# Nine attention transfers per tile, GpSimd folding the squares, cross attention row by row, and a new order of the stages

## The chip, the core and the metric

One core of a Trainium2 chip runs the whole program. The engines are TensorE (PE, its weight loads PEld), VectorE (DVE), ScalarE (ACT), GpSimd (POOL) and SyncE (SP), which here only issues transfers. The metric is the device time of one execution in microseconds.

## The reference

A gated block on x of 4 batch rows x 512 tokens x 128 channels, all in float32. First a cross attention to 32 context tokens per row, then a six-layer local transformer, each added through the tanh of a gate:

```python
x = x + tanh(g_xattn) * xattn(layernorm(x), ctx)        # softmax over 32 context tokens
y = layernorm(x)
for l in range(6):                                      # 16 heads of 64
    t = shift_tokens(y)                                 # half of the channels, one token back
    q, k, v = split(t @ Wqkv[l])
    q, k = l2norm(q) * qs[l], l2norm(k) * ks[l]         # norm over the 64 of a head
    q, k = rotary(q, scale), rotary(k, 1 / scale)
    y = y + local_attention(q, k, v) @ Wo[l]            # window 32: own window and the one before
    y = y + (a * gelu(gate)) @ W2[l] + b2[l]            # a, gate of layernorm(shift(y)) @ W1[l] + b1[l]
x = x + tanh(g_ffn) * y
```

## The kernel before

The token axis is cut into tiles of 128 tokens, four per row, 16 per layer, 96 in all (`G` = 24 pairs of layer and row, `UN` = 4). After a prologue (norm of x, cross attention, second norm, rotary tables by `scale_tables` on GpSimd) every engine runs the same software pipeline: step n executes, in an order written out by hand at the end of its `step`, stages of different tiles. `do(at, 3, score)` is the score of tile n - 3; `do_row(at, 10, turn_back)` runs once per row, for its first tile. `LAST` extra steps drain the pipeline. Engines only meet at semaphores: the order on an engine is fixed, and a stage that waits holds up all that stands behind it.

The way of one tile: SyncE stages its activations in xstage (`stage_tile`, L331). TensorE makes q and k in four 512-column pieces, alternating between the two PSUM banks px0 and px1 (`project_qk`, L605). ScalarE squares each piece into sq (`square`, L464); VectorE multiplies it by the cosine and sine tables into t1 and t2 (`rope_cos` L885, `rope_sin` L900) and sums the squares per head (`sum_squares` L870), `floor_squares`, then ScalarE's `take_root`, VectorE's `invert_root` and GpSimd's `refine_norms` give the inverse norms. GpSimd adds t1 and t2 (`add_parts` L1050) and multiplies by the norm (`over_norm` L1057). `turn` (L619) transposes through the same px banks, ScalarE copies (`copy_turned`), `project_v` (L625) uses px once more, `copy_v` copies to vb. `score` (L640) adds onto masks that ScalarE laid in PSUM (`lay_mask`). `row_max` (L853), `subtract_max` (L862), `exps` (L488, with its table load), `sum_exp`, `invert_sum` and GpSimd's `probabilities` (L1078) form the softmax; `turn_p` (L849) transposes 32x32 blocks into pd, one instruction for the own window, one for the window before.

From pd, SyncE spreads p over partitions with seven transfers of 64 KB (`spread_p`, L345: pT, own and before windows), and for tiles that are not the first of a row four of 16 KB (`spread_edge`, L363: pE) and four of 32 KB (`stack_v`, L373: the last 32 tokens' v of the previous tile, vE). `stack_v` waits for the previous tile's `weigh`, as does `spread_p`. `weigh_edge` (L656) and `weigh` (L662) make the output of the heads, `copy_weighed` copies to oT. Per row: `out_proj` (L685), `add_y1`, `turn_back` (L693), `stats`, `mean_var`, `add_eps`, GpSimd's `invert_deviation`, `norm`, `turn_xn`, `scale_xn`, `ffn_gate`, `gelu`, `ffn_in`, `gate_u`, `ffn_out` (L727), `add_y2`. The order at the end of the loop of TensorE:

```python
do(at, 3, turn, 1) ... do(at, 3, turn, 2) ... do(at, 3, turn, 3) ...
do(at, 3, project_v, 0); do(at, 3, project_v, 1); do_row(at, 10, turn_back) ...
do(at, 0, project_qk, 0); do(at, 0, project_qk, 1); do(at, 3, score) ...
do(at, 0, project_qk, 2) ... do(at, 0, project_qk, 3); do(at, 5, weigh_edge)
do_row(at, 9, out_proj, 1); do(at, 5, weigh); do(at, 2, turn, 0)
```

The prologue: VectorE takes statistics of all 16 tiles (`norm16`, L798), GpSimd raises them to -1/2 in one instruction (L1024, L1043), VectorE normalizes (L806). The softmax of the cross attention ends with a multiplication into px (L830). Meanwhile GpSimd computes the six layers' tables (L1030, L1035). All 16 tiles of y0 are transposed and copied before SyncE stages the first tile. At the end TensorE turns the four rows back, VectorE adds them to x1 (L1014) and SyncE stores them.

Of the kernel before, what the change touches and what calls it, by code (L numbers as in the profile page):

```python
# [19 lines left out]
P = 128  # L20
# [23 lines left out]
def build(nc, x, ctx_in, g_xattn, g_ffn, Wq, bq, Wk, bk, Wv, bv, Wqkv, q_scale, k_scale, Wo, ln_g, ln_b,  # L44
# [19 lines left out]
    with ExitStack() as ctx:  # L64
# [13 lines left out]
        M = [bank("pm0"), bank("pm1")]  # L78

# [15 lines left out]
        x1 = sb("x1", [P, NT, D])  # L95
# [17 lines left out]
        pd = sb("pd", [P, 2, H, WIN])  # L113
        pT = sb("pT", [P, QW, H, WIN])
        pE = sb("pE", [P, 2, 2, QW, WIN])
        vE = sb("vE", [P, 2, 2, DH])
# [15 lines left out]
        ropeb = ex[:, :, :].rearrange("p h j -> p (h j)").rearrange("p (u k d) -> p u k d", u=UN, k=4)  # L132
        early_o = oT[:, :, :].rearrange("p h t -> p (h t)")
# [4 lines left out]
        early = sq[:, 0:10 * NT]  # L138
# [19 lines left out]
        xw_in, const_in, rope_in = sem("xw_in"), sem("const_in"), sem("rope_in")  # L158
# [13 lines left out]
        y_back = sem("y_back")  # L172

# [5 lines left out]
        ss_set = sem("ss_set")  # L179
        floor_set = sem("floor_set")  # L180
# [18 lines left out]
        pE_in, vE_in = sem("pE_in"), sem("vE_in")  # L199
# [39 lines left out]
        LAST = 15  # L239

        def run(eng, step):

            for g in range(GL):
                for u in range(UN):
                    step(Pos(g, u))
            with eng.Fori(GL, G) as g:
                for u in range(UN):
                    step(Pos(g, u))
            for k in range(LAST):
                step(Pos(G + k // UN, k % UN))  # L250

# [27 lines left out]
        def _(sp):  # L279
# [7 lines left out]
            sp.dma_start(bvb, bv.partition_broadcast(P)).then_inc(xw_in, 16)  # L287
            sp.dma_start(bqk[:, 0:1], bq.unsqueeze(1)).then_inc(xw_in, 16)
            sp.dma_start(bqk[:, 1:2], bk.unsqueeze(1)).then_inc(xw_in, 16)
            sp.dma_start(gates[:, 0:1], g_xattn.partition_broadcast(P)).then_inc(xw_in, 16)  # L290
            sp.dma_start(gates[:, 1:2], g_ffn.partition_broadcast(P)).then_inc(xw_in, 16)
            sp.dma_start(maskf[:, :, :], masks).then_inc(const_in, 16)
# [27 lines left out]
            sp.wait_ge(y0_copied, 2 * B)  # L320

            def step(n):
                def stage_tile(m):


                    if m >= NT:
                        sp.wait_ge(xst_set, 2 * (m // UN - B + 1))
                    if m >= UN:
                        sp.wait_ge(v_done, 2 * (m - UN + 1))
# [3 lines left out]
                def spread_p(v):  # L333

                    if v == 0:
                        sp.wait_ge(pT_zero, 2)
                    sp.wait_ge(pd_set, 2 * (v + 1))
                    if v >= 1:  # L340
                        sp.wait_ge(weighed, 4 * v)
                    for w in range(QW):
                        for before in range(2):
                            if w - before >= 0:
                                sp.dma_start(pT[(w - before) * WIN:(w - before + 1) * WIN, w, :, :],  # L345
                                             pd[w * WIN:(w + 1) * WIN, 1 - before, :, :]).then_inc(pT_in, 16)
# [5 lines left out]
                def spread_edge(v):  # L352


                    if v % UN:
                        if v == 1:
                            sp.wait_ge(pT_zero, 2)
                        sp.wait_ge(pd_set, 2 * (v + 1))
                        if v > 1:
                            sp.wait_ge(edge_done, 4 * edges_until(v - 1))  # L360
                        heads = pd[0:WIN, 0, :, :].rearrange("p (a b k) i -> p a b k i", a=2, b=2)
                        for k in range(QW):
                            sp.dma_start(pE[k * WIN:(k + 1) * WIN, :, :, k, :], heads[:, :, :, k, :]).then_inc(pE_in, 16)  # L363

                def stack_v(v):


                    if v % UN:
                        sp.wait_ge(v_copied, 2 * v)
                        sp.wait_ge(weighed, 4 * v)  # L370
# [53 lines left out]
        def _(act):  # L424
# [25 lines left out]
            def step(at):  # L450
# [83 lines left out]
                do(at, 1, take_root)  # L534
                do(at, 0, square, 3)

            run(act, step)


        @block.tensor  # L540
# [622 lines left out]
```

## Time and profile before

| | |
|---|---|
| median of 3 runs | 1684.41 us (1684.19 to 1688.16) |
| the profiled execution: own time, span | 1687.34 us, 1685.5 us |
| busy: PE, DVE, ACT, POOL | 91%, 86%, 70%, 67% of the span |
| mean granted clock of TensorE | 0.972 |
| 16 DMA engines busy | 20.9% for the queue that SyncE fills |

The span runs from the first to the last instruction; the own time is 1.8 us longer. Busy shares are means over a front of about 58 us (cross attention), a long steady part in which every step does the same stages, and an end in which the pipeline drains.

### The profile page before, as it was taken

To read this page: it belongs to the slowest core of one execution; us is meant where nothing else is said; L and a number is where in the kernel's file an instruction comes from. 1 tells how busy PE (TensorE), PEld (TensorE's weight loads), DVE (VectorE), ACT (ScalarE), POOL (GpSimd) and SP (SyncE) were. 2 spreads that over 40 slices of the span, in tenths; PEclk is the share of its full clock that TensorE was granted. 3 is DMA by queue.
4 is the path that set the end of the run, shared out by engine and by line. 5 is a ranking of instruction groups with operands and counts; after the bars stand their busy time and mean duration, and the time that the engine had idled before them with its cause. 6 is when DMAs were issued, how large, how long until landed. Compare 5 with 4: busy or idle time off the path is not lost.

```text
span 1685.5 us, 54080 instructions
## 1 busy us (share of the span) xinstructions
PE 1537.1 (91%) x19782; PEld 890.5 (53%) x19782; DVE 1449.2 (86%) x2549; ACT 1186.1 (70%) x1865; POOL 1132.3 (67%) x932
## 2 busy tenths in 40 slices
PE   4478999999999999999999999999999999999956
PEld 3134555555555555555555555555555555555533
DVE  5578788999999999999999999999999999999633
ACT  2257687787787787787787787787787787787620
POOL 5367676776767777767677677777777677676510
PEclk8699999999999999999999999999999999999978
DMA  4001221211222112232121231121231121221120
GB/s 121 6 16 42 61 68 36 48 43 43 74 71 45 42 41 45 70 75 45 38 45 44 61 85 44 35 50 42 60 82 45 37 52 38 50 63 38 39 46 25
DMA packets 132035, 84.72 MB, mean 50 GB/s; under 512 B 60798, under 2 KB 104956, under 8 KB 131964
## 3 DMA queue, kind: packets, MB, share of 16 engines
q1 hardware_dynamic: 131964, 83.81, 20.9%
q8 instruction: 40, 0.66, 0.2%
q14 instruction: 31, 0.25, 0.1%
HBM read 18.18 MB, written 1.05 MB: 11 GB/s over the span
## 4 chain that ended last, share of the span: by engine, by line
PE 31%; DVE 20%; issue 11%; SPq 10%; ACT 3%; POOL 2%; DMA 2%; DVEq 1%; ACTq 0%; POOLq 0%
PE px L605 7%; PE po L662 5%; PE px L619 4%; SPq L345 4%; DVE t L900 4%; DVE ss L870 3%; PE px L625 3%; DVE t L885 3%; PE pm L727 2%; PE pm L719 2%; SPq L373 2%; DVE ssum L906 2%; DVE pd L849 2%; SPq L363 2%; DMA pE<-pd 2%
## 5 line engine op out<-in xcount | busy, mean ns | idle before, releaser
L1050 POOL TENSOR_TENSOR t<-t 128x1024 f32<-128x1024 f32 x192 | 453.8, 2363 | 15.8 <-DVE t L900 15.8
L605 PE MATMUL px<-wqkv,xstage 128*128 (+1 forms) x768 | 386.1, 615 | 29.6 <-DVE t L900 25.4
L1057 POOL TENSOR_TENSOR qkr<-t,rn 128x1024 f32<-128x1024 f32 x192 | 361.5, 1905 | 8.4 <-PE px L619 7.9
L1078 POOL TENSOR_TENSOR ex<-ex,rsum 128x1024 f32<-128x1024 f32 x96 | 182.8, 1904 | 248.4 <-DVE rsum L911 248.4
L885 DVE TENSOR_TENSOR t<-px,tab 128x512 f32<-128x512 f32 x384 | 262.9, 685 | 91.7 <-ACT sq L464 48.8
L464 ACT ACTIVATE sq<-px 128x512 f32<-128x512 f32 x384 | 226.8, 591 | 108.5 <-PE px L605 104.4
L900 DVE TENSOR_TENSOR t<-px,tab 128x512 f32<-128x512 f32 x384 | 261.0, 680 | 0.0
L605 PEld LDWEIGHTS px<-wqkv,xstage 128*128 128x128 f32 x768 | 135.9, 191 | 210.8 <-issue 111.1
L619 PE MATMUL px<-ident,qkr 128*128 128x128 f32 x1536 | 218.6, 279 | 19.3 <-DVE t L900 12.6
L507 ACT COPY qT<-px 128x512 f32<-128x512 f32 x192 | 108.0, 587 | 171.6 <-PE px L619 171.4
L619 PEld LDWEIGHTS px<-ident,qkr 128*128 128x128 f32 x1536 | 170.6, 141 | 102.7 <-issue 51.2
L870 DVE TENSOR_REDUCE ss<-sq 128x16 f32<-128x1024 f32 x192 | 224.0, 1208 | 0.0
L662 PE MATMUL po<-pT,vb 128*64 128x128 f32 x3072 | 201.9, 283 | 0.0
L662 PEld LDWEIGHTS po<-pT,vb 128*64 128x64 f32 x3072 | 178.8, 141 | 24.3 <-issue 18.2
L625 PE MATMUL px<-wqkv,xstage 128*128 (+1 forms) x384 | 186.1, 607 | 0.4 <-ACT kT L507 0.4
L685 PE MATMUL pm<-oT,wo 128*128 128x512 f32 x384 | 182.2, 598 | 0.1
L640 PEld LDWEIGHTS ps<-kT,qT 64*32 64x32 f32 x12288 | 134.7, 105 | 81.2 <-issue 79.5
L640 PE MATMUL ps<-kT,qT 64*32 64x64 f32 x12288 | 152.6, 225 | 7.7 <-issue 5.9
L507 ACT COPY kT<-px 128x512 f32<-128x512 f32 x192 | 108.2, 589 | 71.7 <-PE px L619 71.6
L862 DVE TENSOR_TENSOR ex<-ps,smax 128x512 f32<-128x512 f32 x192 | 132.7, 691 | 11.9
L456 ACT COPY oT<-po 128x512 f32<-128x512 f32 x192 | 113.7, 594 | 33.7 <-PE po L662 18.9
L849 DVE STREAM_TRANSPOSE pd<-ex 128x512 f32<-128x512 f32 x192 | 126.5, 670 | 11.7 <-DMA pE<-pd 6.0
(126 smaller groups left out, 2017.3 us busy)
## 6 DMA issues: line engine op xcount, KB each, us to landing
pT<-pd SPq DMA_DIRECT2D x672, 64.0 KB
wqkv<-in_L_ffn_Wqkv_dram SPq DMA_DIRECT2D x36, 256.0 KB, 3.1
vE<-vb SPq DMA_DIRECT2D x288, 32.0 KB, 1.9
xstage<-xst SPq DMA_DIRECT2D x96, 64.0 KB, 1.9
pE<-pd SPq DMA_DIRECT2D x288, 16.0 KB, 1.9
wo<-in_L_ffn_Wo_dram SPq DMA_DIRECT2D x6, 512.0 KB
w<-in_L_ffn_W_dram SPq DMA_DIRECT2D x6, 341.0 KB, 3.5
x<-in_x_dram SPq DMA_DIRECT2D x4, 256.0 KB, 3.5
```

The costliest lines, as they stand in the source:

```text
L464: act.activation(sq[:, c * 512:(c + 1) * 512], X[c % 2][:, :], ACT.Square).then_inc(squared, 1)
L507: act.copy(dst, src).then_inc(turned_copied, 1)
L605: pe.matmul(X[c % 2][:, :], xstage[:, p.u, :], w, start=True, stop=True).then_inc(qk_done, 1)
L619: last = pe.transpose(X[k % 2][:, j * P:(j + 1) * P], qkr[:, c:c + P], ident[:, :])
L625: pe.matmul(X[c][:, :], xstage[:, n.u, :], w, start=True, stop=True).then_inc(v_done, 1)
L640: last = pe.matmul(S[q][w * WIN:(w + 1) * WIN, h * 2 * WIN:(h + 1) * 2 * WIN], qT[64 * q:64 * q + 64, tp, h, w * WIN:(w + 1) * WIN], kT[64 ...
L662: return pe.matmul(O[i // 2][64 * par:64 * par + 64, hq * P:(hq + 1) * P], vb[:, v.u, ch], pT[:, :, par * HP + hp, :], start=first and hq ...
L870: dve.tensor_reduce(ss[:, rp, k * H:(k + 1) * H, 0], sq[:, k * INNER:(k + 1) * INNER].rearrange("p (h d) -> p h d", d=DH), AX.X, ALU.add). ...
L885: dve.tensor_tensor(t1[:, r.u % 2, cs].rearrange("p (h d) -> p h d", d=DH), src, tb[:, c // 2, :].unsqueeze(1).to_broadcast([P, HP, DH]), ...
L900: dve.tensor_tensor(t2[:, cs].rearrange("p (h n d) -> p h n d", n=2, d=HALF), swapped, sines.unsqueeze(1).to_broadcast([P, HP, 2, HALF]), ...
L1050: pool.tensor_tensor(t1[:, n.u % 2, ks], t1[:, n.u % 2, ks], t2[:, ks], ALU.add)\
L1057: pool.tensor_tensor(qkr[:, k * INNER:(k + 1) * INNER].rearrange("p (a d) -> p a d", d=DH), t1[:, n.u % 2, k * INNER:(k + 1) * INNER].rear ...
```

## The change

- **Transfers.** `turn_p` writes pown and pbef in place of pd, in head order. pbef has 128 columns per head of which 32 are filled and the others stay zero, so `spread_edge` is one transfer of 128 runs of 2 KB at steps of 480 elements. vE gets two buffers and `stack_v` is one transfer, which waits for `weigh_edge` of an earlier tile. `spread_p` still has seven, the three of the window before first, gathered from pbef in runs of 32 elements. The queue's order in a step is stage, edge, p, v; lags are 5, 5, 3 in place of 6, 6, 5.
- **Squares.** GpSimd adds the second half of each head's squares onto the first (`fold_squares`); `sum_squares` waits for it and reads half the elements.
- **Front.** Norm, statistics and power go row by row; weights and biases have semaphores of their own; `scale_tables` runs for three layers, waits for xp, and runs for three more; rows 1 to 3 of y0 are transposed ahead of steps 1 to 3, through other banks.
- **x1** shares its place with the second wqkv buffer: it is stored in the output after the cross attention and loaded again in the last layer (xend).
- **End.** The turns, additions and stores of three rows stand within the draining steps. `LAST` is 14.
- **Order.** VectorE, ScalarE, TensorE and GpSimd each have a new order of stages.

The core of the diff:

```diff
+        pown = sb("pown", [P, H, WIN])
+        pbef = sb("pbef", [P, H, QW * WIN])
-        vE = sb("vE", [P, 2, 2, DH])
+        vE = sb("vE", [P, 2, 2, 2, DH])
...
+                        runs = pbef[0:WIN, :, :].rearrange("p h i -> p (h i)")[:, 0:QW * 480]
+                        src = bass.AP(runs.tensor, runs.offset, [list(runs.ap[0]), [480, QW], [1, 512]])
+                        sp.dma_start(pE[:, :, :, :, :].rearrange("p b a k i -> p (b a k i)"), src).then_inc(pE_in, 16)
...
-                do_tile(6, spread_p)
-                do_tile(6, spread_edge)
-                do_tile(5, stack_v)
                 do_tile(0, stage_tile)
-                do_tile(6, next_wqkv)
+                do_tile(5, spread_edge)
+                do_tile(5, spread_p)
+                do_tile(3, stack_v)
+                do_tile(5, next_wqkv)
...
                 def sum_squares(r, k):
                     rp = r.u % 2
-                    wait(dve, squared, r, 4, 2 * k + 2)
+                    wait(dve, folded, r, 2, k + 1)
                     dve.tensor_reduce(ss[:, rp, k * H:(k + 1) * H, 0],
-                                      sq[:, k * INNER:(k + 1) * INNER].rearrange("p (h d) -> p h d", d=DH),
+                                      sq[:, k * INNER:(k + 1) * INNER].rearrange("p (h d) -> p h d", d=DH)[:, :, 0:HALF],
                                       AX.X, ALU.add).then_inc(ss_set, 1)
...
-            for l in range(L):
+            for l in range(L // 2):
                 scale_tables(l)
-            pool.wait_ge(xs_ve, 2)
+            pool.wait_ge(xp, 1)
+            for l in range(L // 2, L):
+                scale_tables(l)
+            for b in range(B):
+                invert16(1, b)
...
+                def fold_squares(r, k):
+                    wait(pool, squared, r, 4, 2 * k + 2)
+                    s4 = sq[:, k * INNER:(k + 1) * INNER].rearrange("p (h d) -> p h d", d=DH)
+                    pool.tensor_tensor(s4[:, :, 0:HALF], s4[:, :, 0:HALF], s4[:, :, HALF:DH], ALU.add)\
+                        .then_inc(folded, 1)
```

The new orders, cut to stage, chunk and lag (a lag of 9 or more runs once per row):

```text
PE:   ffn_in 1 (12), ffn_out 2 (13), project_v 0 1 (3), ffn_gate 2 (12), out_proj 0 (9),
      project_qk 0 1 (0), weigh_edge (5), score (3), project_qk 2 (0), ffn_in 2 (12), ffn_in 0 (11),
      out_proj 1 (9), turn_xn (10), project_qk 3 (0), ffn_out 0 (12), out_proj 2 3 (9), weigh (5),
      turn 0 (2), ffn_gate 0 (10), turn 1 (2), turn_back (9), ffn_gate 1 (11), ffn_out 1 (12), turn 2 3 (2)
ACT:  copy_v 0, lay_mask 0, copy_v 1, lay_mask 1 (3), square 0 (0), gelu 2 (12), square 1 (0), exps (4),
      square 2 (0), take_root (1), square 3 (0), scale_xn (10), gelu 0 (11), copy_weighed 0 (5),
      copy_turned 0 1 (2), gelu 1 (11), copy_turned 2 3 (2), copy_weighed 1 (5)
DVE:  rope_sin 3 (1), invert_root (2), gate_u 0 (12), gate_u 2 (13), row_max 0 (4), turn_p 0 1 (5),
      add_y1 0 1 (10), sum_squares 0 (1), subtract_max 0 (4), stats 0 (10), add_y2 0 (13), row_max 1 (4),
      stats 1-3, mean_var, add_eps (10), subtract_max 1 (4), gate_u 1 (12), sum_squares 1 (1),
      norm 0-2 (10), add_y2 1 (13), norm 3 (10), floor_squares (1), rope_cos/sin 0 1 (0), sum_exp (4),
      rope_cos/sin 2 (0), invert_sum (4), rope_cos 3 (0)
POOL: fold_squares 1 (1), refine_norms (2), over_norm 0 (2), invert_deviation (10), over_norm 1 (2),
      add_parts 1 (1), fold_squares 0 (0), add_parts 0 (0), probabilities (4)
```

## Rows read from the trace of the kernel before

**Rows 1.** Busy us of each engine in ten steady rows, then clock, DMA share.

```profile
394.00:1040.00 646.00, 624.08 (x8332) 363.02 (x8330) 596.35 (x1028) 497.05 (x781) 467.29 (x374) 1.00 0.23 55
```

**Rows 2.** The transposes of turn_back (L693) in the same window.

```profile
L693 PE MATMUL pm<-ident,fT x44: 272/273/325, 398.4 to 1036.6; 128*128 128x128 f32 x44
```

**Rows 3.** TensorE timeline in one step: start, us, engine, line.

```profile
765.16 1.48 PE L640 MATMUL ps<-kT,qT 64*32 64x64 f32 x128
...
768.44 1.88 PE L605 MATMUL px<-wqkv,xstage 128*128 x4
770.16 1.88 PE L685 MATMUL pm<-oT,wo 128*128 128x512 f32 x4
771.97 1.97 PE L662 MATMUL po<-pT,vb 128*64 128x128 f32 x32
773.87 1.09 PE L619 MATMUL px<-ident,qkr 128*128 128x128 f32 x8
774.80 1.88 PE L685 MATMUL pm<-oT,wo 128*128 128x512 f32 x4
```

**Rows 4.** Waits in the same ten rows: us in total, times, longest.

```profile
PE po L656 <- DMA pE<-pd: 6.2, 9, 1.5
```

**Rows 5.** SyncE's queue, one tile: start, us of issuing, line.

```profile
742.39 2.51 SPq L373 DMA_DIRECT2D vE<-vb  x4
...
746.29 4.36 SPq L345 DMA_DIRECT2D pT<-pd  x7
750.75 2.58 SPq L363 DMA_DIRECT2D pE<-pd  x4
```

**Rows 6.** Part 6 of the page: KB each, us from issue to landing.

```profile
wqkv<-in_L_ffn_Wqkv_dram SPq DMA_DIRECT2D x36, 256.0 KB, 3.1
...
pE<-pd SPq DMA_DIRECT2D x288, 16.0 KB, 1.9
```

**Rows 7.** The end of the run, timeline of TensorE.

```profile
1565.52 1.02 PE L605 MATMUL px<-wqkv,xstage 128*128 x2
...
1627.00 3.63 PE L662 MATMUL po<-pT,vb 128*64 128x128 f32 x32
...
1643.95 3.63 PE L662 MATMUL po<-pT,vb 128*64 128x128 f32 x32
```

**Rows 8.** Groups by line: busy us, mean ns of one, idle before.

```profile
L1050 POOL TENSOR_TENSOR t<-t 128x1024 f32<-128x1024 f32 x192 | 453.8, 2363 | 15.8 <-DVE t L900 15.8
...
L1057 POOL TENSOR_TENSOR qkr<-t,rn 128x1024 f32<-128x1024 f32 x192 | 361.5, 1905 | 8.4 <-PE px L619 7.9
L885 DVE TENSOR_TENSOR t<-px,tab 128x512 f32<-128x512 f32 x384 | 262.9, 685 | 91.7 <-ACT sq L464 48.8 <-POOL qkr L1057 39.7 <-issue 0.5
...
L464 ACT ACTIVATE sq<-px 128x512 f32<-128x512 f32 x384 | 226.8, 591 | 108.5 <-PE px L605 104.4 <-DVE ss L870 2.8
L870 DVE TENSOR_REDUCE ss<-sq 128x16 f32<-128x1024 f32 x192 | 224.0, 1208 | 0.0
...
L853 DVE TENSOR_REDUCE smax<-ps 128x8 f32<-128x512 f32 x192 | 130.6, 680 | 5.9 <-PE ps L640 5.9
...
L488 ACT ACT_TABLE_LOAD x94 | 120.6, 1283 | 1.7
...
L488 ACT ACTIVATE ex<-ex 128x1024 f32<-128x1024 f32 x96 | 101.5, 1057 | 1.0
```

**Rows 9.** The front, timeline of all engines.

```profile
15.11 0.79 POOL L1030 TENSOR_TENSOR tab<-ex,oT 128x256 f32<-128x256 f32 x1 [3.07 <-DMA b2p<-in_L_ffn_b_dram]
...
29.94 4.43 DVE L830 TENSOR_TENSOR vb<-vb,rsum 128x512 f32<-128x512 f32 x1
...
32.96 0.87 POOL L1035 TENSOR_TENSOR tab<-ex,oT 128x128 f32<-128x128 f32 x2
...
46.07 2.90 POOL L1043 TENSOR_TENSOR sq<-sq,mhalf 128x16 f32<-128x16 f32 x1 [12.25 <-DVE sq L803]
...
58.24 3.70 PE L605 MATMUL px<-wqkv,xstage 128*128 128x512 f32 x4 [0.88 <-DMA xstage<-xst]
```

More of the change, by code:

```diff
@@ L198, in build @@
         pT_in = sem("pT_in")
[L199 removed]
+        pE_in = sem("pE_in")
+        vE_in = [sem(f"vE_in{k}") for k in range(2)]
         edge_done = sem("edge_done")
@@ L237, in row, with run @@
             return at.g % B
-        LAST = 15
-        def run(eng, step):
+        LAST = 14
+        TURN_AT, ADD_AT = (4, 4, 6), (5, 5, 7)
+        def run(eng, step, first=None, last=None):
             for g in range(GL):
                 for u in range(UN):
+                    if first and g == 0 and 0 < u < B:
+                        first(u)
                     step(Pos(g, u))
@@ L579, in _, with turn_y0 @@
                 last.then_inc(xatt, 1)
-            for b in range(B):
+            def turn_y0(b):
                 pe.wait_ge(x1_set, b + 1)
@@ L756, in step @@
+                do_row(at, 9, out_proj, 3)
                 do(at, 5, weigh)
                 do(at, 2, turn, 0)
-                do_row(at, 12, ffn_in, 2)
-            run(pe, step)
-            for b in range(B):
+                do_row(at, 10, ffn_gate, 0)
+                do(at, 2, turn, 1)
+                do_row(at, 9, turn_back)
+                do_row(at, 11, ffn_gate, 1)
+                do_row(at, 12, ffn_out, 1)
+                do(at, 2, turn, 2)
+                do(at, 2, turn, 3)
@@ L768, in _, with turn_rows @@
                 for u in range(UN):
-                    last = pe.transpose((S + M)[b][:, u * 64:u * 64 + 64], xst[64:P, b, u * P + 1:(u + 1) * P + 1],
+                    last = pe.transpose(Z[b // 2][1][:, part + u * 64:part + u * 64 + 64], xst[64:P, b, u * P + 1:(u + 1) * P + 1],
                                         ident[64:P, 64:P])
                 last.then_inc(y_back, 1)
+            def turn_rows(k):
+                for b in range(B - 1):
+                    if k == TURN_AT[b]:
+                        turn_out(b)
+            run(pe, step, turn_y0, turn_rows)
+            turn_out(B - 1)
         @block.vector
@@ L1086, in invert_deviation @@
                         .then_inc(rstd_set, 1)
+                do(at, 1, fold_squares, 1)
+                do(at, 2, refine_norms)
+                do(at, 2, over_norm, 0)
+                do_row(at, 10, invert_deviation)
                 do(at, 2, over_norm, 1)
                 do(at, 1, add_parts, 1)
-                do_row(at, 10, invert_deviation)
+                do(at, 0, fold_squares, 0)
+                do(at, 0, add_parts, 0)
                 do(at, 4, probabilities)
-                do(at, 1, refine_norms)
-                do(at, 0, add_parts, 0)
-                do(at, 1, over_norm, 0)
             run(pool, step)
```

319 lines of the change are left out of this document (179 added, 140 removed).

## The prediction

> **What bounds the kernel now.** First the window of ten rows in steady state [rows 1]: of 646 us TensorE is busy 624, VectorE 596, ScalarE 497, GpSimd 467. So nothing is idle enough to be ignored, and the busy share alone names no bound. The line `turn_back`, which runs once per batch row and layer, gives the period [rows 2]: eleven groups of four transposes, the last transpose 1036.6 - 398.4 us after the first; less the 0.3 us inside a group that is 63.8 us per row, or 15.95 us per tile.
>
> A busy TensorE is not a full one, because the ends of its matmuls overlap what follows. Read start to start in the timeline [rows 3]: two 512-column products take 1.72 us (768.44 to 770.16), the scores of a tile 1.48, `weigh` 1.90, eight transposes 0.93. A row has 20.5 such pairs (8 of `project_qk`, 4 of `project_v`, 4 of `out_proj`, 4.5 of the feed-forward), so 35.3, plus 5.9 scores, 7.6 `weigh`, 7.4 + 0.9 transposes and about 1.5 for three `weigh_edge`: 58.6 us. TensorE's sequence is full for 58.6 of 63.8 us, VectorE for 596/646 x 63.8 = 58.9, GpSimd for 46.1. Two engines share the limit, and 5 us per row are handovers.
>
> One handover is visible by name: `weigh_edge` waits for the transfer of pE, 6.2 us in this window [rows 4]. Its origin is SyncE's queue [rows 5]. After the `weigh` of one tile SyncE issues four transfers of vE (2.5 us), the stage of a later tile, seven of pT (4.4) and four of pE (2.6), each about 0.6 us, and the last lands 1.9 us later [rows 6]: near 12 us, and with `weigh_edge` and `weigh` some 14.5 of a 15.95 us tile. In the drain, where TensorE has little else, this loop is the period: 1643.95 - 1627.00 = 16.95 us between two `weigh` [rows 7].
>
> **The change, step by step. The fold.** `sum_squares` reads 512 in place of 1024 elements per partition. Now 1208 ns; the reduction of 512 elements takes 680 ns [rows 8]. That one reads PSUM and sq lies in SBUF, but both are one-input reductions; I take 0.57 us saved, twice per tile, 4.6 us per row. VectorE's work goes to 54.3 us, and this is paid by GpSimd: an add of 512 elements twice per tile. The row of 1024-element adds shows 2363 ns, that is 1.2 us for half, and no more than 2.36 if cost went by something other than elements. With 1.2: 8 x 1.2 = 9.6, GpSimd 55.7 us per row. At 2.36 it would be 46.1 + 18.9 = 65.0, over today's period. I take 1.2, as two inputs at full length cost in proportion to elements nearest to it (1905 ns where one input is broadcast, 2363 where none is).
>
> The GPSIMD Engine Reference (section Performance versus the Vector engine) of the Trainium skill speaks against such a move: an fp32 add of 2048 elements takes 4497 ns on GpSimd and 2293 on VectorE. By it the half-size add would be an estimated 1.1 us, and the row's GpSimd work 0.8 us less than my sum; it makes GpSimd the dearer place, which matters only if GpSimd becomes the bound.
>
> **Transfers.** A tile that had 15 attention transfers (7 + 4 + 4) has 9 (7 + 1 + 1). vE has two buffers and is issued two tiles earlier in the queue, no longer behind the previous `weigh`. pE is issued ahead of pT, and only needs the first transpose. What is left between one `weigh` and the next is at most seven pT issues and a landing: 4.4 + 1.9 = 6.3 us, plus `weigh`, 8.3 us, well below a tile. The pE transfer now carries 256 KB where four carried 16 KB; it is bounded by 1.9 us (pE now) and 3.1 us (256 KB of wqkv) [rows 6]. I take 2.9. It is issued about 0.1 us after `turn_p` 0 and must land before `weigh_edge`, which now stands ahead of `score`; at most that costs 1 us in the one step per row where `turn_p` runs late. pT from pbef is gathered in 128-byte runs, as pE is now, which lands in 1.9 us. So the transfer wait of [rows 4], 0.6 us per row, goes.
>
> **The order.** I laid one row out, four steps, each engine in its written order, with the durations of [rows 3, 8] and 0.1 us per handover. Two chains matter. First the two banks px0 and px1: `project_qk` 0, `square` 0.59, rope 2 x 0.6, `exps` with its table load (1.28 + 1.06) and that of `take_root` before `square` 3, rope of chunk 3, `turn` 1 to 3 alternating with four ScalarE copies, `project_v`, copy, next `project_qk`: 13.3 us without row work. Second GpSimd: `rope_cos` 0 of a tile waits for `over_norm` 1 of two tiles earlier, which in the new order comes after `fold_squares` 1, `refine_norms` and `over_norm` 0 of the same step. GpSimd then goes `add_parts` 1, fold 0, `add_parts` 0, `probabilities`, fold 1, about 14.1 us round, 15.1 in the step with `invert_deviation`. It stays fed as long as 2.4 us of rope end before its 3.5 us of `add_parts` and fold do, which they do.
>
> From `project_qk` 0 to the next one: the step with `out_proj` and `turn_back` 16.6 (TensorE's own work 16.0); the next, with the norm, 13.5 (GpSimd ends late, so the following `rope_cos` 0 starts 3.3 us after its `project_qk` where it could at 2.4); the third, with `gelu` 0 and 1 and a third table load, 16.2; the fourth, with most of the feed-forward, 16.2. Sum 62.5 us, 1.3 less than 63.8. Floors for the bounds: 58.6 us of TensorE work plus 0.4 of unavoidable handover per step gives 60.2; above, no gain. Full rows run from about step 13 to step 95, 20.5 rows: 20.5 x 1.3 = 27 us. The first 13 steps took about (1565.5 - 58.2 - 82 x 15.95)/13.5 = 14.8 us each [rows 7, 9], against GpSimd's new 14.1: I take nothing there.
>
> At nothing I cost three edits. The two transposes of `turn_p` write the heads in another order, 512 elements as before; they lie on VectorE, which has 4.6 us per row to spare, and at twice their price that is used up. The final additions' copy of x1 comes back as four loads of about 0.6 us of SyncE's time in the last layer, where its queue has 6 transfers less per tile. The copies of `copy_weighed` write every second head block, same size, on ScalarE, idle for 149 of the 646 us.
>
> **The front.** Now the first `project_qk` is at 58.24 us [rows 9]. Row by row the first norms end an estimated 1.9 us sooner: GpSimd's power over all sixteen tiles took 2.90 us, and VectorE waited for it; with a quarter per row it lies beside the statistics of the next. GpSimd computes half the tables and then waits for xp. Then the multiply into px at L830 has no GpSimd beside it: it took 4.43 us during the tables, while VectorE's other instructions of 512 elements take 0.68 to 0.69 [rows 8]; 3.7 us sooner. xp is ready near 28.8 in place of 34.4. All tables took 15.1 to 33.8 us, and the second half of them, 9.1 us, ends at 37.9, and blocks the first row's power until then, where VectorE has its input ready at 35: 3 us lost again. Next, SyncE puts four stores of x1 ahead of the first stage, and waits for the fourth x1 row, near 44.2. First stage 44.7, landed 47.2: 11 us saved. Bounds: 8 (tables slower) and 14 (no wait behind the stores).
>
> The row with L830 agrees with the Trainium skill, SBUF — State Buffer, section SBUF: two separate sides: a VectorE instruction with two SBUF inputs and a GpSimd instruction lock each other out for a whole instruction. By it nothing of the loop would change price, since every two-input VectorE instruction there takes one input from PSUM, and the fold would add no blocking.
>
> **The tail.** The last `project_qk` starts at 1565.52 and the last `weigh` ends at 1647.5 [rows 7], 82 us. By hand the new order reaches the last score about 5 us sooner, and the transfer loop shrinks from 16.95 by 2.5 (vE), 2.6 (pE) and more: about 10 us per tile for three tiles. The last `weigh` then ends some 62 us after the last `project_qk`, 20 us less, which I take; bounds 8 (feed-forward work stands between) and 26. That three of the four output rows are turned, added and stored early can only shorten the end, and I do not price it.
>
> **Sum.** Against this execution's own 1687.3 us (span 1685.5): -11 - 27 - 20 = -58, 1629.3. The own time lies 2.9 us above the median of 1684.4; against the median 1626.
>
> **Rivals.** (a) TensorE gets filled: rows at 60 to 61.5 us. For: VectorE, as full as TensorE in [rows 1], loses 4.6 us. Against: GpSimd's 55.7 us, reached by few handovers. At 60.8: a further 1.7 x 20.5 = 35 us less, 1591. (b) The handovers take the loop's gain back: `turn_p` waits for `probabilities`, which is last in GpSimd's step, and pE's landing moves onto TensorE; rows stay near 63.8, front and tail alone give 31 us: 1653. (c) Slower: GpSimd becomes the bound because the half-size add costs as much as a full one. Decisive from 31/20.5 = 1.5 us per row over 63.8, that is 65.3, or (65.3 - 46.1 - 0.6)/8 = 2.3 us per fold. At 2.36 plus waits of one us per row, 66.0: 2.2 x 20.5 - 31 = +14, 1698. For: the reads are in runs of 32 elements; against: `over_norm` with runs of 64 and a broadcast is cheaper than the plain add. (d) It nets out: fold near 2.2 us, or tail and front half as large with rows 0.8 us longer: 1684.
>
> **How the numbers follow.** Forecast (rows 61.5 to 63.2 us) 0.50; (a) 0.20; (b) 0.18; (d) 0.05; (c) 0.07. The forecast's own range is 1608 to 1642. With (a) at one end and (b) at the other the range is 1582 to 1664. About 0.3% (5 us) is what a measurement can tell from no change. Faster 0.88, same 0.05, slower 0.07.
>
> **What the changed profile would show.** `sum_squares` near 640 ns, `fold_squares` near 1200 ns (2300 would be rival c); `turn_back` groups 62.5 us apart (60 is a, 63.8 is b); GpSimd busy near 89% of a row, VectorE near 87%; no wait of `weigh_edge` for pE above 1 us; first `project_qk` near 47 us and L830's successor near 0.7 us; from the last `project_qk` to the last `weigh` about 64 us. I would be wrong if strided adds on GpSimd are dear, if pE's landing is over 3 us, or if the hand layout missed a wait that recurs in every step.

## Result and profile after

The changed kernel takes 1634.33 us (median of five runs, 1631.18 to 1637.22) against 1684.41 (five runs, 1684.19 to 1688.16). The ratio is 0.970 with a 95% interval of 0.968 to 0.971, so 50 us are saved; the forecast was 1626, 58 us saved. The profiled execution took 1633.79 us, span 1631.8 where it was 1685.5. The total lies near the forecast because misses of both signs cancel, which is luck. Read from the starts of the same events in both traces (us, span in the last column):

```text
                     first project_qk   score of tile 0   12       92        95        span
before                    58.24              96.6        283.65   1560.72   1606.85   1685.5
after                     42.58              78.56       254.32   1523.94   1569.62   1631.8
saved in the stretch      15.7               2.4         11.3     7.4       0.4       16.5
forecast                  11                 ------ 0 ------      27        (with end) 20
```

The groups of the page that answer to [rows 8]; the last line but one is the new `fold_squares`, the last `add_eps`, which had 159 ns and was not priced:

```profile
L1147 POOL TENSOR_TENSOR t<-t 128x1024 f32<-128x1024 f32 x192 | 454.1, 2365 | 11.8 <-DVE t L968 11.8
L1154 POOL TENSOR_TENSOR qkr<-t,rn 128x1024 f32<-128x1024 f32 x192 | 362.2, 1903 | 88.5 <-PE px L656 71.3
L953 DVE TENSOR_TENSOR t<-px,tab 128x512 f32<-128x512 f32 x384 | 263.3, 686 | 128.4 <-ACT sq L498 69.0
L938 DVE TENSOR_REDUCE ss<-sq 128x16 f32<-128x512 f32 x192 | 127.1, 663 | 0.7
L1140 POOL TENSOR_TENSOR sq<-sq 128x512 f32<-128x512 f32 x192 | 244.6, 1274 | 15.3 <-ACT sq L498 15.2
L1018 DVE TENSOR_SCALAR ve<-mv 128x4 f32<-128x4 f32 x24 | 22.9, 955 | 0.8
```

Each of the three large groups keeps its price; `sum_squares` fell from 1208 to 663 ns. But VectorE's idle time in front of L953 rose from 91.7 to 128.4 us. The same in a window of ten steady rows, which answers to [rows 1]:

```profile
360.00:1010.00 650.00, 634.29 (x8396) 364.80 (x8395) 564.34 (x1043) 503.62 (x791) 571.44 (x457) 1.00 0.32 64
```

VectorE is down to 87% of the time and GpSimd up to 88%, as forecast. The groups of `turn_back` in that window, answering to [rows 2]:

```profile
L733 PE MATMUL pm<-ident,fT x44: 272/273/273, 360.9 to 996.0; 128*128 128x128 f32 x44
```

(996.0 - 0.3 - 360.9)/10 = 63.5 us per row, where it was 63.8 and 62.5 was forecast. The 63.8 is a mean of two kinds of row: from score to score most rows of the kernel before take 63.3 to 63.5 us from tile 20 on, and every fourth 64.4 to 64.7. In the one from 477.9 us, the loads of w1 and w2 (issued from 474.77 to 476.53) stand ahead of those of p and pE in SyncE's queue, and `weigh_edge` waits for pE:

```profile
484.99 0.66 PE L656 MATMUL po<-pE,vE 128*64 128x128 f32 x8 [1.26 <-DMA pE<-pd]
```

In the changed kernel all rows take 63.4 to 63.7. So what the part from tile 12 on gained is the late rows and the first two (66.0 and 64.9 us before); the ordinary row is as long as before. One row of the changed kernel, cut at the starts of its scores, without the fourth step (stretch, us, then busy time of TensorE, its weight load, VectorE, ScalarE, GpSimd):

```profile
920.92:938.48 17.56, 17.37 (x214) 9.82 (x213) 16.40 (x36) 11.85 (x19) 12.28 (x12) 1.00 0.34 77
938.48:952.53 14.05, 13.29 (x205) 7.86 (x203) 11.80 (x22) 12.03 (x20) 13.66 (x12) 1.00 0.38 77
952.53:968.50 15.97, 15.43 (x207) 8.70 (x205) 13.45 (x23) 13.86 (x23) 15.49 (x13) 1.00 0.36 73
```

The step with `out_proj` and `turn_back` comes first: TensorE is busy for 17.37 of 17.56 us. In the next two GpSimd is the fullest engine, 13.66 of 14.05 and 15.49 of 15.97. In the fourth, 968.50 to 984.37, TensorE is busy throughout. The waits of the window (us in all, times, longest) name what a row now stands on:

```profile
POOL qkr L1154 <- PE px L656: 37.3, 21, 3.9
...
DVE t L953 <- ACT sq L498: 24.1, 43, 1.1
DVE t L953 <- POOL qkr L1154: 22.4, 21, 1.6
...
PE px L642 <- DVE t L968: 10.8, 21, 0.5
...
PEld po L696 <- DMA pE<-pbef: 7.6, 10, 0.8
```

TensorE's own wait for pE [rows 4] is gone, and a wait of its weight load of 0.8 us at most is left. In its place `rope_cos` (L953) waits 22.4 us for GpSimd's `over_norm` (L1154). The transfers, as [rows 6]: the one issue of pE lands after 4.0 us, outside the 1.9 to 3.1 that were the bounds.

```profile
pE<-pbef SPq DMA_DIRECT2D x72, 256.0 KB, 4.0
wqkv<-in_L_ffn_Wqkv_dram SPq DMA_DIRECT2D x36, 256.0 KB, 3.0
vE<-vb SPq DMA_DIRECT2D x72, 128.0 KB, 2.7
```

The front, as [rows 9]: L830 is now L895 and takes 0.69 us in place of 4.43, the stores of x1 are out of the queue at 40.4, and `project_qk` starts at 42.58.

```profile
24.31 0.69 DVE L895 TENSOR_TENSOR vb<-vb,rsum 128x512 f32<-128x512 f32 x1
...
29.82 10.59 SPq L337 DMA_DIRECT2D out_dram<-wqkv  x4
...
34.12 1.99 POOL L1106 TENSOR_TENSOR sq<-sq,mhalf 128x4 f32<-128x4 f32 x2
...
40.45 2.48 SPq L350 DMA_DIRECT2D xstage<-xst  x4
...
42.58 3.78 PE L642 MATMUL px<-wqkv,xstage 128*128 128x512 f32 x4 [4.21 <-DMA xstage<-xst]
```

The tail, as [rows 7]: last `project_qk`, then the last three `weigh`.

```profile
1527.87 1.02 PE L642 MATMUL px<-wqkv,xstage 128*128 x2
...
1571.61 1.97 PE L702 MATMUL po<-pT,vb 128*64 128x128 f32 x32
...
1578.88 0.66 PE L696 MATMUL po<-pE,vE 128*64 128x128 f32 x8 [4.24 <-DMA pE<-pbef]
...
1582.39 3.68 PE L702 MATMUL po<-pT,vb 128*64 128x128 f32 x32 [0.95 <-DMA pT<-pown]
...
1593.97 1.97 PE L702 MATMUL po<-pT,vb 128*64 128x128 f32 x32 [2.25 <-DMA pT<-pown]
```

The loop of transfers is now 11.6 us (1593.97 - 1582.39) where it was 16.95. From the last `project_qk` to the end of the last `weigh` it takes 68 us, where it was 82 and 62 was forecast. The granted clock is 1.00 (2.4 GHz) in the window of ten rows, as before. Outside it, it is a mixture of 1.2 and 2.4 GHz and came out higher: 1.00 after 0.98 from the score of tile 0 to that of tile 12, and 0.87 after 0.72 from the score of tile 95 to the end of the last `weigh`. TensorE idles less in the second (busy for 18.9 of 26.4 us, where it was 23.4 of 40.6). What part of the savings there comes with the clock, no run separates.

### The profile page after: what moved, and what is told of

It is laid out like the page before. It is cut to its first block and busy times, and to the rows that moved or that the text cites. A ratio compares the mean times of both kernels' runs of the same rounds, so it can differ in the third digit from the quotient of the medians.

```text
span 1631.8 us, 54049 instructions
## 1 busy us (share of the span) xinstructions
PE 1532.0 (94%) x19782; PEld 874.8 (54%) x19782; DVE 1350.3 (83%) x2555; ACT 1186.1 (73%) x1865; POOL 1371.7 (84%) x1130
## 5 line engine op out<-in xcount | busy, mean ns | idle before, releaser
L1147 POOL TENSOR_TENSOR t<-t 128x1024 f32<-128x1024 f32 x192 | 454.1, 2365 | 11.8 <-DVE t L968 11.8
L642 PE MATMUL px<-wqkv,xstage 128*128 (+1 forms) x768 | 405.7, 622 | 37.9 <-DVE t L968 32.6
L1154 POOL TENSOR_TENSOR qkr<-t,rn 128x1024 f32<-128x1024 f32 x192 | 362.2, 1903 | 88.5 <-PE px L656 71.3
L953 DVE TENSOR_TENSOR t<-px,tab 128x512 f32<-128x512 f32 x384 | 263.3, 686 | 128.4 <-ACT sq L498 69.0
L1140 POOL TENSOR_TENSOR sq<-sq 128x512 f32<-128x512 f32 x192 | 244.6, 1274 | 15.3 <-ACT sq L498 15.2
L642 PEld LDWEIGHTS px<-wqkv,xstage 128*128 128x128 f32 x768 | 128.0, 190 | 209.7 <-issue 118.6
L656 PEld LDWEIGHTS px<-ident,qkr 128*128 128x128 f32 x1536 | 166.4, 141 | 88.0 <-ACT qT L541 33.5
L702 PEld LDWEIGHTS po<-pT,vb 128*64 128x64 f32 x3072 | 167.3, 138 | 77.0 <-issue 67.2
L702 PE MATMUL po<-pT,vb 128*64 128x128 f32 x3072 | 190.6, 277 | 3.5 <-DMA pT<-pown 3.5
L662 PE MATMUL px<-wqkv,xstage 128*128 (+1 forms) x384 | 185.7, 606 | 4.3 <-ACT kT L541 4.3
L725 PE MATMUL pm<-oT,wo 128*128 128x512 f32 x384 | 176.1, 592 | 0.0
L974 DVE TENSOR_REDUCE ssum<-ex 128x16 f32<-128x1024 f32 x96 | 116.5, 1213 | 33.9 <-ACT ex L522 33.9
L548 ACT COPY vb<-px 128x512 f32<-128x512 f32 x192 | 112.9, 588 | 33.8 <-PE px L662 33.7
```

Source lines behind the costliest of these rows:

```text
L642: pe.matmul(X[c % 2][:, :], xstage[:, p.u, :], w, start=True, stop=True).then_inc(qk_done, 1)
L656: last = pe.transpose(X[k % 2][:, j * P:(j + 1) * P], qkr[:, c:c + P], ident[:, :])
L662: pe.matmul(X[c][:, :], xstage[:, n.u, :], w, start=True, stop=True).then_inc(v_done, 1)
L702: return pe.matmul(O[i // 2][64 * par:64 * par + 64, hq * P:(hq + 1) * P], vb[:, v.u, ch], pT[:, :, 2 * hp + par, :], start=first and hq = ...
L725: last = pe.matmul(M[0][:, :], wo[:, h, :], oT[:, h, :], start=(h == 0), stop=(h == HP - 1))
L953: dve.tensor_tensor(t1[:, r.u % 2, cs].rearrange("p (h d) -> p h d", d=DH), src, tb[:, c // 2, :].unsqueeze(1).to_broadcast([P, HP, DH]), ...
```

## Experiments

The theory to be tried first was: the front and the transfers gave most, the fold gives VectorE room that nobody uses, and its load on GpSimd costs something. Its rival was the forecast's: VectorE's relief pays for part of the gain.

**The fold taken out.** `e1_no_fold`, from the changed kernel:

```diff
-                    wait(dve, folded, r, 2, k + 1)
+                    wait(dve, squared, r, 4, 2 * k + 2)
...
-                do(at, 1, fold_squares, 1)
...
-                do(at, 0, fold_squares, 0)
```

> The changed kernel without the fold: VectorE sums all 64 squares of a head again, GpSimd adds nothing. Theory G (after the change GpSimd paces the step with the norm, where it is busy without a gap for 14.1 us, and TensorE the other three): that step shortens, VectorE's 4.6 us more per row are partly covered; row 62.8 to 64.0 us, time 1618 to 1645. Theory V (VectorE's relief is what the loop gained): row 64.5 us or more, time 1655 or more.

Measured: 1622.30 us, ratio to before 0.963 (0.961 to 0.965), within theory G's range. The change without the fold is 12 us faster than with it. Its window shows VectorE at 608.86 of 650 us (94%), the sums again at full length, and yet shorter rows:

```profile
360.00:1010.00 650.00, 639.90 (x8441) 368.48 (x8439) 608.86 (x1052) 506.34 (x795) 477.54 (x386) 1.00 0.33 64
```

The wait that differs is the one of `rope_cos` for GpSimd: 1.8 us where the changed kernel has 22.4.

```profile
POOL qkr L1154 <- PE px L656: 85.0, 42, 4.2
...
DVE t L953 <- POOL qkr L1154: 1.8, 11, 0.2
```

**The stages kept, the load taken away.** `e2_fold_one_head` adds the halves of one head in sixteen and waits as the change does; `sum_squares` still reads half of the elements, so the norms leave out half of the squares of fifteen heads:

```diff
-                    pool.tensor_tensor(s4[:, :, 0:HALF], s4[:, :, 0:HALF], s4[:, :, HALF:DH], ALU.add)\
+                    pool.tensor_tensor(s4[:, 0:1, 0:HALF], s4[:, 0:1, 0:HALF], s4[:, 0:1, HALF:DH], ALU.add)\
```

> The changed kernel with a fold over one head of 16 only, so that the wait and the order stay and nearly all of its 1.27 us goes (the norms come out wrong; only the time is read). Theory G: the step with the norm drops from 14.06 us to about 13, the next by up to 1.6 us of waiting for over_norm; row 61.5 to 62.5, time 1585 to 1612. Theory T (TensorE's own sequence and its px handovers pace every step): row 63 to 63.5, time 1625 to 1634.

Measured: 1620.56 us, 0.961 (0.959 to 0.964), the same as e1 and between the ranges of the two theories. So neither the two more handovers nor VectorE's load set the period: e2 has VectorE's relief and e1 has not, and the rows of both are 62.9 us. What costs is the time of the adds on GpSimd, 63.5 - 62.9 = 0.6 us per row. It comes in one of the four steps, after the score of tile 0 of a row: 15.99 us with the fold, 15.44 in e1, 15.46 in e2; the other three agree to 0.06. GpSimd's timeline in that step of the changed kernel is nearly without a gap:

```profile
942.52 2.37 POOL L1147 TENSOR_TENSOR t<-t 128x1024 f32<-128x1024 f32 x1
944.84 1.91 POOL L1175 TENSOR_TENSOR ex<-ex,rsum 128x1024 f32<-128x1024 f32 x1
946.70 1.28 POOL L1140 TENSOR_TENSOR sq<-sq 128x512 f32<-128x512 f32 x1
...
949.31 3.76 POOL L1154 TENSOR_TENSOR qkr<-t,rn 128x1024 f32<-128x1024 f32 x2 [0.16 <-POOL rn L1171]
```

In e1 the same two `over_norm` come after a gap, in which GpSimd waits for TensorE; so they are not late:

```profile
946.69 3.76 POOL L1154 TENSOR_TENSOR qkr<-t,rn 128x1024 f32<-128x1024 f32 x2 [0.91 <-PE px L656]
```

And VectorE in the changed kernel stands behind them twice per row:

```profile
939.22 0.69 DVE L953 TENSOR_TENSOR t<-px,tab 128x512 f32<-128x512 f32 x1 [0.56 <-POOL qkr L1154]
...
953.28 0.69 DVE L953 TENSOR_TENSOR t<-px,tab 128x512 f32<-128x512 f32 x1 [1.62 <-POOL qkr L1154]
```

In e2 the two waits are 0.56 and 1.15 us and the step is as short as in e1. So about that much is slack, and the folds use it up. Where between 1.15 and 1.62 us it ends was not measured.

**The tables of GpSimd in one piece.** `e3_tables_ahead`, from the changed kernel:

```diff
-            for l in range(L // 2):
-                scale_tables(l)
-            pool.wait_ge(xp, 1)
-            for l in range(L // 2, L):
+            for l in range(L):
```

> The changed kernel with all six layers' tables computed before GpSimd looks at anything else, as before the change; the multiply into px at the end of the cross attention's softmax then runs beside them. If the two engines exclude each other there: that multiply takes 4 us or more in place of 0.69, the first project_qk comes 2 to 4 us later, time 1636 to 1638. If it was chance: no difference in that multiply, and the front ends earlier by up to 1 us.

Measured: 1637.78 us, 0.972 (0.971 to 0.974), 3.5 us more than the change. The first `project_qk` is at 48.98, 6.4 us later, where 2 to 4 were expected. In the profiled executions the score of tile 12 is 7.0 us later and the end 5.5, of which the medians show 3.5. The multiply is back beside the tables, at twelve times its price:

```profile
25.10 8.34 DVE L895 TENSOR_TENSOR vb<-vb,rsum 128x512 f32<-128x512 f32 x1
```

**Only that edit, in the kernel before.** `e10_before_tables`:

```diff
-            for l in range(L):
+            for l in range(L // 2):
+                scale_tables(l)
+            pool.wait_ge(xp, 1)
+            for l in range(L // 2, L):
```

> The kernel before with one edit: GpSimd makes three layers' tables, waits for the cross attention's probabilities and makes the other three. Exclusion theory: the multiply into px falls from 4.43 to 0.69 us and the first project_qk comes about 3 to 4 us earlier, as GpSimd's second half is ready before the second norm asks for it; time 1680 to 1682. If GpSimd's second half then stands in the way: the multiply is short and the first project_qk unchanged, 1684.

Measured: 1680.83 us, 0.998 (0.997 to 0.999), with the multiply at 0.69 us and the first `project_qk` at 55.45, 2.8 sooner. In whole time both directions give 3.5 us for this edit (1637.8 - 1634.3, 1684.4 - 1680.8). At the first `project_qk` it is worth 2.8 us in the kernel before and 6.4 in the changed one. The rest of the front's 15.7 us comes from its other parts (norms row by row, separate semaphores, later rows turned in the first steps), which no run takes apart.

**The fold alone, in the old order.** `e4_before_fold`, from the kernel before; both adds are put after the `add_parts` of their chunks:

```diff
-                    wait(dve, squared, r, 4, 2 * k + 2)
+                    wait(dve, folded, r, 2, k + 1)
...
+                do(at, 1, fold_squares, 1)
...
+                do(at, 0, fold_squares, 0)
```

> The kernel before with the fold alone, placed behind the two add_parts in GpSimd's order; everything else as before. Theory V: VectorE's 4.6 us per row come back at least in part, row 62 to 63.5 us, 1650 to 1680. Theory G: GpSimd gets 10 us per row more in an order that was not made for it, over_norm comes later and the turns wait: row 64 to 67, 1690 to 1760.

Measured: 2342.62 us, 1.390 (1.388 to 1.393), far outside both ranges; a row takes 92.2 us. No engine is near full: from 360 to 1010 us VectorE is busy for 395 and GpSimd for 395 of 650 us, TensorE for 494 at a granted clock of 0.88. The sums wait for the folds 196.5 us in 49 waits, which is 7 us per tile, and ScalarE's squares wait 199.2 us for TensorE and TensorE's `project_qk` 86.4 for VectorE: by these totals the engines wait for each other in a ring, of which the fold is one link. The run says what a fold in a bad place costs, 658 us, and nothing on its work.

**The old orders with the new front, transfers and end.** `e5_old_order` is e1 with the written orders of before (one tile later at the end, LAST 15) and the weight reloads at lags 12, 15, 15:

```diff
-        LAST = 14
+        LAST = 15
...
-                do_tile(10, next_wo)
-                do_tile(13, next_w1)
-                do_tile(14, next_w2)
+                do_tile(12, next_wo)
+                do_tile(15, next_w1)
+                do_tile(15, next_w2)
```

> Front, transfers and end as changed, but no fold and the four engines' orders of before (LAST 15, the weights' reloads at their old lags). Theory O (the order shortened the fill, the last row's way and the loop; the transfers only took the pE waits): the first project_qk comes at 43 us, full rows take 63.3 to 63.8 us, the drain loses its transfer loop; time 1640 to 1660. Rival S (front and transfers bring nearly everything and the order nothing): time 1618 to 1630, equal to the changed kernel without the fold.

Measured: 1665.26 us, 0.990 (0.988 to 0.991), 5 us above theory O's range. Rows are 63.1 to 63.2 us, but 67 to 69 at each change of layer, where TensorE waits for weights (waits between 284 and 1560 us):

```profile
PE pm L750 <- DMA w<-in_L_ffn_W_dram: 16.5, 5, 3.6
```

These lags are one step too late, so the run mixes two things. `e9_old_order_reloads` takes that out:

```diff
-                do_tile(12, next_wo)
-                do_tile(15, next_w1)
-                do_tile(15, next_w2)
+                do_tile(11, next_wo)
+                do_tile(14, next_w1)
+                do_tile(14, next_w2)
```

> The kernel with the old orders and no fold once more, the reloads of wo, w1 and w2 one step earlier in SyncE's queue (lags 11, 14, 14), where they stood relative to stage_tile before the change. If the 67 to 69 us rows at each change of layer came from the late reload of w1 alone: they fall to 64 to 65, time 1640 to 1648, and what is left to the new orders is about 20 us. If they belong to the old order as such: no change, 1660 to 1667.

Measured: 1639.37 us, 0.974 (0.972 to 0.976), with no row of the loop above 63.2 us from tile 20 on. One step of lag of the weight reloads was worth 26 us. The run also divides the gain: front, transfers and end without the fold and with the old orders give 45 us, the new orders 17 more (1639.4 to 1622.3), and the fold takes 12 back. By stretch of the table above, e9 against before saves 14.4, 6.5, 12.3, 1.8 and 12.9 us (the second is up to tile 12); in the loop it is the waits for late transfers that go, which in the kernel before stand as

```profile
PEld po L656 <- DMA pE<-pd: 13.9, 9, 2.3
PE po L656 <- DMA pE<-pd: 9.0, 14, 1.5
```

between 284 and 1560 us, and in e9 are not among the waits. e1 against e9 saves 0.3, 4.3, 5.8, 1.6 and 5.0.

**Copies of v ahead of the mask.** Three kernels move ScalarE's `copy_v` 0 and 1 ahead of `lay_mask` 0: e6 in e1, e7 with the fold of the first chunk only, e8 in the changed kernel.

```diff
-                do(at, 3, lay_mask, 0)
                 do(at, 3, copy_v, 1)
+                do(at, 3, lay_mask, 0)
```

> The changed kernel without the fold, and ScalarE copies both halves of v before it lays the first mask; project_qk 1 then no longer waits for a copy behind a mask. If the handovers of px between TensorE and ScalarE pace the steps without a full TensorE sequence: two to three steps per row shorten by 0.3 to 0.4 us, time 1602 to 1614. If VectorE, now at 94 percent, paces them: no gain, 1620 to 1624.

> The changed kernel with the fold for q only (k's squares are summed whole by VectorE) and the same two copies of v side by side. Handover theory: time 1600 to 1614, within 5 us of the kernel without any fold. VectorE theory: 8 us or more faster than it. GpSimd theory (over_norm is late as soon as GpSimd has 5 us per row more): 5 us or more slower than it.

> The changed kernel as it is, with the two copies of v side by side. Handover theory: 1622 to 1632, a gain below that without the fold, as over_norm holds back one step in four. GpSimd theory: 1632 to 1636, no gain.

Measured: e6 1619.09 (0.963, 0.961 to 0.965), e7 1620.18 (0.964, 0.962 to 0.966), e8 1632.89 us (0.970, 0.969 to 0.972). The copies are worth at most 3 us, within what the runs can tell, so the handover theory's 1602 to 1614 did not come. e6 is near the VectorE theory's 1620 to 1624, but e2, with VectorE relieved, is no faster either. One fold per tile is free (e7 is 1.1 us above e6), the second costs 13 us (e8 - e7), so the cost is not in proportion to GpSimd's load. The one that e7 leaves out is also the one that stands straight ahead of `refine_norms` and `over_norm`; whether its place or the number of folds decides, these runs do not tell apart. e6 is faster than both kernels, by 65 us and 15 us.

**Fifteen issues.** `e11_fifteen_issues` is e1 with pE and vE each in four transfers again, in their new places; the same edit is made for vE:

```diff
-                        sp.dma_start(pE[:, :, :, :, :].rearrange("p b a k i -> p (b a k i)"), src).then_inc(pE_in, 16)
+                        for k in range(QW):
+                            sp.dma_start(pE[k * WIN:(k + 1) * WIN, :, :, k, :].rearrange("p b a i -> p (b a) i"),
+                                         pbef[0:WIN, QW * k:QW * (k + 1), 0:WIN]).then_inc(pE_in, 16)
```

> The changed kernel without the fold and with four transfers each for pE and vE (15 issues per tile, pE 16 KB and vE 32 KB each), in the new places of the queue and with two buffers of vE. Theory Q (place and buffer broke the loop from weigh to weigh, the count of issues is nearly free): within 5 us of the kernel with nine, 1618 to 1628. Theory N (the number of issues counts): 5 more issues of 0.6 us in three tiles of four lie on the way to weigh in every row and in the drain, 1635 or more.

Measured: 1622.77 us, 0.964 (0.962 to 0.966), equal to e1, as theory Q has it. The number of issues is not what the transfers gave. What is left is vE's second buffer, the earlier waits and the place in the queue, which no run takes apart. Four issues cost SyncE more, but each lands after 1.9 us in place of 4.0.

**Less work for TensorE.** `e12_less_out_proj` is e1 without two of the four products of `out_proj`, which is half of the output projection:

```diff
+                    if k in (1, 2):
+                        return
```

> The changed kernel without the fold and without out_proj 1 and 2, that is half of the output projection, 3.4 us of TensorE work per row in the step from the third to the fourth score of a row (the output is wrong by that half; only the time is read). Theory T (what paces that step is TensorE's own full sequence): the step falls from 17.56 to 14.1 to 14.6 us, the row from 62.9 to 59.5 to 60, time 1540 to 1560. Rival (px's round between TensorE, ScalarE and VectorE paces it too): the step stays above 16, time 1585 or more.

Measured: 1721.97 us, 1.021 (1.017 to 1.025). With less work it is 6% slower than e1. The step in which both products stood fell from 17.56 to 16.8 us, though 3.4 us of work left it: there TensorE now waits for VectorE. A different step rose from 15.4 to 22 us, with a stall that no semaphore explains, and the page counts 202 packets of instructions where e1 has 40 (the first wait below is of the shorter step, the second of the longer):

```profile
912.33 0.65 PE L735 MATMUL pm<-ident,fT 128*128 128x128 f32 x4 [2.15 <-DVE fT L1001]
...
946.75 1.12 PE L761 MATMUL pm<-xnT,w 128*128 128x512 f32 x2 [3.43 <-issue]
```

```profile
q8 instruction: 202, 3.31, 0.8%
```

The granted clock falls too, to 0.84 to 0.92 in most of the long steps, where e1 has 1.00. Neither theory is met by the total, and this run does not say what the loop would be without that work. It does say that, in this order of stages, the longest step shortens by 0.8 us at full clock and is then held by VectorE. Two things speak for the stall being the loading of code: in e1 no instruction packet comes between 387 and 1529 us, while in e12 they come throughout, and one at 943.7 lies in the stall that ends at 946.75. It was not tried by itself.

## Why the prediction was right on the total and wrong in its terms

- **The loop, 27 us forecast, 7 measured.** The term mis-sized is the row of 62.5 us, which measured 63.5, outside the forecast's own 61.5 to 63.2. From `project_qk` 0 to the next one the forecast had 16.6, 13.5, 16.2 and 16.2; the same four steps of the row at 919.11 are 16.68, 14.05, 16.26 and 16.42 us. More than half of the miss lies in the second, with the norm. The fold is not to blame for that step, which takes 13.99 in e1. In it and in the third, `rope_cos` 0 starts 3.44 us after its `project_qk` (the forecast has 3.3 for one of them); which handover behind that was too short stays open. The fold is in the third: 15.72 in e1, 16.26 with it. The forecast had named GpSimd's chain and said that it stays fed; `rope_cos` waits 1.62 us for `over_norm` there, and e1 prices that at 0.6 us per row.
- **TensorE's share of it.** Over the four steps TensorE is busy for 62.0 us, where the forecast had a sequence of 58.6 and a floor of 60.2. In the first, "TensorE's own work 16.0" shows 16.5 busy. Part of the difference is time at changes of kind: two matmuls of `project_qk` behind a score take 0.96 us, and 0.86 between long products. Part is short waits that a busy record hides: the weight load at 936.83 follows the end of `copy_v` at 936.72, and two matmuls start 0.56 us apart in place of 0.43. How the 3.4 us divide is not shown. So much of what the forecast called handovers lies inside TensorE's busy time, and rival (a), rows at 60 to 61.5 us, asked for less than that time.
- **The first 13 steps, 0 forecast, 13.7 measured.** "against GpSimd's new 14.1: I take nothing there" failed: from the first `project_qk` to the fourteenth a step takes 13.7 us on the mean, where it was 14.7, so 14.1 was no floor there. With the fold or without it the filling is shorter: front and transfers save 6.5 (e9), the orders 4.3 and the fold 2.8 (254.3 against 258.1 at tile 12, of which 1.0 is its earlier start; 1.2 between e8 and e6). This is the one place where VectorE's relief paid: e2, which has it without the adds, needs 4.1 us less than e1 up to tile 12.
- **The front, 11 forecast, 15.7 measured**, beyond the upper bound of 14 (the ten kernels with this front start at 42.58 to 43.85, so 14.4 to 15.7). The multiply fell as forecast to 0.69 us. The first norms end at 13.4 us, where they ended at 17.65 and 15.7 was taken; xp is ready at 25.0 and not near 28.8, and the second half of the tables ends at 34.1, not at 37.9.
- **The tail, 20 forecast, 16.9 from tile 92 on**, within the bounds of 8 to 26. To the end of the last `weigh`, which the forecast's 20 meant, it is 14 from the last `project_qk` on. The transfer loop fell to 11.6 us and not to about 10: the landing of pE, 4.0 in place of 2.9 us, stands in it, and `weigh_edge` waits 4.24 us for it.
- **The fold.** 1274 ns against 1.2 us and `sum_squares` 663 ns against 640: both prices were near. What failed is what they were taken to buy. VectorE's 4.6 us per row bought nothing in the loop, and the fold as a whole costs 12 us: -3.8 up to tile 12, +10.6 in the loop, +4.5 behind it. Here 1.27 us of GpSimd were paid for 0.55 us of VectorE. The GPSIMD Engine Reference of the Trainium skill, section Performance versus the Vector engine, has an fp32 add at 1.96 times VectorE's time on GpSimd and keeps elementwise work on VectorE as its rule, by which the fold would have been left out. The trace agrees: 1274 ns for the fold and 680 to 686 for VectorE's two-input instructions of 512 elements (one input in PSUM), and e1 is 12 us faster.
- **Transfers.** In the loop there is no wait of `weigh_edge` for pE over 1 us, as said, though the landing of 4.0 us is over the 3 that the forecast gave as a sign of being wrong. By e11 the gain does not lie in the count of issues.
- **Terms at nothing.** `turn_p` and `copy_weighed` kept their prices (705 and 668 ns against 670, 594 against 594). `add_eps` did not: "By it nothing of the loop would change price" failed for it, 159 ns to 955, or 0.8 us of VectorE per row.
- **Rivals.** (b) came close in its mechanism, rows at 63.5, though the waits were others than it named (`turn_p` behind `probabilities` is 0.4 us, pE's landing 0.8). Its sum, 1653, was too high because front, first steps and tail gave 46 us and not 31. (a), (c) and (d) did not occur.

With the measured terms the sum is 15.7 + 13.7 + 7.4 + 0.4 + 16.5 = 53.7 us of the two spans; the medians give 50, as the profiled execution of the kernel before lay 2.9 us above its median. That two terms too high and two too low nearly gave the total is luck.

## What to carry to other kernels

Work moved from a full engine to a less full one was worth nothing in the loop here, because the full one's load did not set the period. Look at what stands behind the new instruction in the receiving engine's written order, and how much slack that has (here a delay of 1.15 us was free and one of 1.62 was not). Before a sequence laid out by hand is trusted, let it give back the steps of the trace of before; the sum of single prices came out too short here (58.6 for 62.0 us busy). Ask whether the period is a mean over unlike rows (63.4 and 64.5 us in the kernel before). Price start-up, end and each change of layer from their own rows; here 46 of 54 us came from outside the steady rows.

## What the runs showed of the hardware

- **A VectorE instruction of 4 elements can wait for GpSimd.** `add_eps` reads and writes SBUF and takes 159 ns in the kernel before, 160 in e9, 688 in e1 and 955 in the changed kernel. In the first two no GpSimd instruction runs beside any of the 24; in the other two one does in nearly all. In the timeline of the changed kernel:

```profile
934.00 1.90 POOL L1154 TENSOR_TENSOR qkr<-t,rn 128x1024 f32<-128x1024 f32 x1 [3.02 <-PE px L656]
934.91 1.02 DVE L1018 TENSOR_SCALAR ve<-mv 128x4 f32<-128x4 f32 x1
936.11 1.02 POOL L1182 TENSOR_TENSOR rstd<-ve,mhalf 128x4 f32<-128x4 f32 x1 [0.20 <-DVE ve L1018]
```

  It ends at 935.93, 0.03 us after the GpSimd instruction beside it (935.90), and in e1 at 934.37 after 934.33. With the multiply at L895 (0.69 us alone, 4.43 or 8.34 beside the tables) that is one VectorE instruction with two SBUF inputs and one with a single input that wait until GpSimd is done. SBUF — State Buffer of the Trainium skill, section SBUF: two separate sides, names instructions with two SBUF inputs and those in a two-port mode as the ones that GpSimd blocks; the trace agrees for the first, save that the multiply waited for a run of GpSimd instructions and not for one (the tables end at 33.83 and it at 34.37 in the kernel before, 32.90 and 33.44 in e3), and the second would account for `add_eps`, though no row shows its mode.
- **The same GpSimd add on half the elements** takes 1274 ns for 2365: an estimated fixed part of 0.18 us, from 2 x 1274 - 2365, if the rest goes by elements (the shorter one reads in runs of 32).
- **Landing grew with what one issue carries**: between places on the chip 1.9 us for 16 KB of pE, 1.8 for 32 of vE (e11), 2.7 for 128 of vE and 4.0 for 256 of pE in packets of 2 KB; 3.0 for 256 KB of wqkv from DRAM. What stands behind an issue in the queue differs too.
- **Removing instructions from a loop can cost 6%**: e12 against e1, with five times as many instruction packets, stalls of 3.1 to 3.6 us on TensorE that have no releaser, and a granted clock of 0.96 for 1.00 between 360 and 1010 us.
